# Gate logits of the last block on VectorE, and twelve hidden items ahead instead of eight

**Profile.** One profiled execution on the slowest core, in us unless ns is written; L12 is line 12 of the kernel. 1 busy time (PEld: TensorE's weight loads), 2 busy tenths in 40 slices (PEclk: granted clock), 3 DMA queues, 4 the chain that ended last, 5 costly groups with the idle time before them and its releaser, 6 DMA issues.

```text
span 1836.3 us, 30908 instructions
## 1 busy us (share of the span) xinstructions
PE 1694.4 (92%) x10037; PEld 1352.7 (74%) x10038; DVE 992.4 (54%) x1773; ACT 563.5 (31%) x850; POOL 187.2 (10%) x263
## 2 busy tenths in 40 slices
PE   5999998888879999999999999999999999988795
PEld 4998888887776777777777778666677777776584
DVE  7999999998863301111165665744304323435236
ACT  2135677888880100000010111334200000014342
POOL 4000000000001100000000000000000000336653
PEclk8999999999999999999999999989999999999798
DMA  4103344554569444454444446700273344533365
GB/s 97 1 34 128 142 172 184 205 206 191 223 240 353 135 143 146 139 171 150 136 128 122 130 134 157 188 1 0 69 261 109 124 125 125 151 115 104 110 185 180
DMA packets 137065, 262.27 MB, mean 143 GB/s; under 512 B 22252, under 2 KB 74751, under 8 KB 136750
## 3 DMA queue, kind: packets, MB, share of 16 engines
q1 hardware_dynamic: 116968, 237.54, 39.8%
q0 software_dynamic: 5808, 14.70, 2.2%
q10 hardware_dynamic: 14230, 9.29, 1.7%
HBM read 161.65 MB, written 108.09 MB: 147 GB/s over the span
## 4 chain that ended last, share of the span: by engine, by line
issue 55%; PE 26%; ACT 7%; DVE 5%; POOL 2%; another core or an unknown queue 1%; DVEq 1%; DMA 1%; ACTq 1%; SPq 0%; POOLq 0%
PE ps L2179 12%; PE ps L2180 4%; PE ps L2210 4%; ACT wide L882 4%; ACT ps L826 3%; PE ps L2416 2%; PE ps L2432 2%; POOL routed_tokens L1225 1%; DVE act_c L1404 1%; PE ps L2424 1%; PE ps L2408 1%; DVEq L1848 0%; ACTq L869 0%; PE ps L2078 0%
## 5 line engine op out<-in xcount | busy, mean ns | idle before, releaser
L2210 PE MATMUL ps<-wide 128*128 128x320 f32 (+1 forms) x2000 | 532.2, 426 | 0.0
L2210 PEld LDWEIGHTS ps<-wide 128*128 128x128 f32 x2000 | 378.6, 190 | 141.8 <-ACT act_c L1016 0.3
L2179 PE MATMUL ps<-early,act_c 128*128 128x200 bf16 x2400 | 297.0, 253 | 47.8 <-ACT ps L826 27.1
L2179 PEld LDWEIGHTS ps<-early,act_c 128*128 128x128 bf16 x2400 | 221.4, 98 | 62.5 <-issue 61.3
L2210 PE MATMUL ps<-wide,act_a 128*128 128x320 f32 (+1 forms) x1000 | 264.4, 426 | 2.3 <-ACTq L914 1.7
L2210 PEld LDWEIGHTS ps<-wide,act_a 128*128 128x128 f32 x1000 | 189.8, 190 | 75.5 <-issue 3.5
L882 ACT COPY wide<-ps 128x832 f32<-128x832 f32 x200 | 169.9, 850 | 129.8 <-PE ps L2180 128.1
L826 ACT ACTIVATE ps<-wide 128x832 f32 (+1 forms) x200 | 173.4, 868 | 41.7 <-ACT wide L882 33.3
L1404 DVE TENSOR_TENSOR act_c<-act_a,pair_tab 128x3072 bf16<-128x3072 bf16 x98 | 169.7, 1751 | 19.7 <-PE ps L2180 19.7
L1532 DVE TENSOR_TENSOR wide<-ps,rows 128x1280 f32<-128x1280 f32 x10 | 14.9, 1492 | 268.2 <-PE ps L2227 268.2
L2179 PE MATMUL ps<-act_a,act_c 128*128 128x200 bf16 x1152 | 140.2, 251 | 13.2 <-ACT ps L826 5.6
(11 more groups left out here) (268 smaller groups left out, 1829.5 us busy)
## 6 DMA issues: line engine op xcount, KB each, us to landing
wide<-weight_matrix SPq DMA_DIRECT2D x90, 800.0 KB, 4.5
wide<-count_matrix SPq DMA_DIRECT2D x45, 800.0 KB, 4.5
weight_matrix<-wide SPq DMA_DIRECT2D x60, 480.0 KB, 2.5
count_matrix<-wide SPq DMA_DIRECT2D x60, 480.0 KB, 2.6
weight_matrix<-wide SPq DMA_DIRECT2D x20, 560.0 KB, 2.7
count_matrix<-wide SPq DMA_DIRECT2D x20, 560.0 KB, 2.7
wide<-weight_matrix SPq DMA_DIRECT2D x20, 400.0 KB, 3.7
routed_tokens<-in_x_dram SPq DMA_DIRECT2D x2, 3072.0 KB, 30.6
```

The costliest lines, as they stand in the source:

```text
L2179: nc.tensor.matmul(weights, hot_parts[:, slot % PART_SLOTS, part, two, :, k], hot_key[mask_slot][:, mask_two, 0:WCOLS, k], start=False, st ...
L2210: i = nc.tensor.matmul(ps[:, 2 * sub + h, 0:n], features[:, q * QUADS + t, h * P:(h + 1) * P], moving, start=q == 0 and t == 0, stop=q == ...
```

**Timings so far.**

- time, median: 1837.45 us
- profiled execution, its own time: 1838.04 us
- span of the profiled execution: 1836.3 us
- TensorE busy: 1694.4 us (92%)
- VectorE, ScalarE busy: 992.4 us (54%), 563.5 us (31%)
- TensorE's mean granted clock, whole span: 0.979
- TensorE busy and granted clock, 1190 to 1200 us: 8.82 of 10 us, 0.80
- TensorE busy and granted clock, each window of 10 us from 1210 to 1250: 10.00 of 10 us, 1.00

**Computes.**

```python
x = x + gnn(layernorm(x))          # two rounds of (x + A x) W, layer norm, gelu; then a projection
# the feed-forward layer, on layernorm(x):
all_out = experts_mlp(x, eW1, eb1, eW2, eb2, eW3, eb3)   # 4 experts: 256 -> 128 -> 64 -> 256, relu
shared = shared_mlp(x, sW1, sb1, sW2, sb2, sW3, sb3)     # 256 -> 256 -> 128 -> 256, relu
gates = softmax(x @ gW + gb)                             # 4 logits for a node
topv, topi = top_k(gates, 2)
topw = softmax(topv)
x = x + shared + sum(all_out[topi] * topw)
x = x + gcn(layernorm(x))          # its features are scaled by the node's degree (dinv) first
x = x + moe(layernorm(x))
```

**Patch.** Three things change. AHEAD goes from 8 to 12, in the loop and in the first blocks. The gate logits of the last block are made on VectorE by 20 multiply-and-reduce instructions instead of 20 small matmuls; 9 of them stand before the gating of block 0 and 11 behind it, and ScalarE's two exponentials of that block follow item 11 of block 1. And at the end of pass 2 ScalarE copies the last sums before the first exponential of the block before, not after it. The gates of block 1 are split before the logits' second run.

```diff
@@ -103,7 +103,7 @@
 OPERANDS = (0, 3, 2)
 PRODUCTS = 3
 ITEMS = 18
-AHEAD = 8
+AHEAD = 12
 
 NORMS = 1 + 5 * SUPERS
 
@@ -218,7 +218,6 @@
         expert_w1 = early_at(2560, EXPERTS, KD, EH1)
         expert_w2 = early_at(3584, EXPERTS, EH2)
         expert_w3 = early_at(3840, PAIRS, D)
-        gate_w = early_at(4352, KD, EXPERTS)
         moe_w2 = early_at(0, KD, MOES * D)
 
         shared_b1, shared_b2 = cols[:, 0:2], cols[:, 2:3]
@@ -602,7 +601,7 @@
             part = slice(h * EH2, (h + 1) * EH2)
             weight_loads += [(expert_w3[part, :, :], a["L0_ffn_eW3"].rearrange("(q h) p n -> h p q n", h=2)[h]),
                              (expert_b2[part, :], a["L0_ffn_eb2"].rearrange("(q h) p -> h p q", h=2)[h])]
-        weight_loads += [(gate_w, split_rows(a["L0_ffn_gW"])), (gate_rows[:, :], a["L0_ffn_gb"].partition_broadcast(P)),
+        weight_loads += [(gate_rows[:, :], a["L0_ffn_gb"].partition_broadcast(P)),
                          (shared_b1, column(a["L0_ffn_sb1"])), (shared_b2, column(a["L0_ffn_sb2"])),
                          (expert_b1, a["L0_ffn_eb1"].rearrange("e p -> p e"))]
         weight_loads += [(router[:, k, :], a["L1_ffn_router_w"].rearrange("e (k p) -> k p e", p=P)[k]) for k in range(KD)]
@@ -979,16 +978,6 @@
                 act.wait_ge(side_taken[k], STEPS[k] + s * STEPS[k] + step + 1)
                 act.sem_inc(norm_kept, 1)
 
-            def last_norm_transposed(s):
-
-                act.wait_ge(side_ready[1], s * STEPS[1] + 4)
-
-                act.wait_ge(norm_kept, 1 + s)
-                act.copy(z_t[:, :, :], halves_ps(4)).then_inc(side_taken[1], 1)
-                act.wait_ge(side_taken[1], STEPS[1] + s * STEPS[1] + 4)
-                act.sem_inc(side_operand[1], 1)
-                act.copy(act_a_t[:, :, nodes(s)], z_t[:, :, :]).then_inc(norm_kept, 1)
-
             def second_layer(s, before, last=False):
                 if before is not None:
                     gelu_second(before)
@@ -997,10 +986,9 @@
                 if before is not None:
                     norm_transposed(1, before, 3, act_a_t)
 
+                    if last:
+                        take_sums(1, s, 1)
                     exponential(2 * before, EXPERTS)
-                if last:
-                    take_sums(1, s, 1)
-                if before is not None:
                     exponential(2 * before + 1, EXPERTS)
                 if not last:
                     take_sums(1, s, 1)
@@ -1029,11 +1017,11 @@
                 hidden_items(0, range(8, 11))
                 gelu_transposed(s)
                 hidden_items(0, range(11, ITEMS))
-                hidden_items(1, range(0, 5))
-                last_norm_transposed(s)
-                hidden_items(1, range(5, 6))
+                hidden_items(1, range(0, 6))
+                norm_transposed(1, s, 3, act_a_t)
+                hidden_items(1, range(6, 9))
                 take_gate_rows(0)
-                hidden_items(1, range(6, AHEAD))
+                hidden_items(1, range(9, AHEAD))
                 exponential(2 * s, EXPERTS)
                 exponential(2 * s + 1, EXPERTS)
 
@@ -1597,21 +1585,26 @@
             def ffn_logits_of(s):
 
                 gate = ffn_logit
-                for n in range(SUPER * EXPERTS):
+                ffn_products(range(SUPER * EXPERTS))
+                dve.tensor_tensor(gate, gate, gate_rows[:, :].unsqueeze(1).broadcast_to([P, SUPER, EXPERTS]), ALU.add)
+                dve.drain()
+                softmax_in(gate, EXPERTS)
+
+            def ffn_products(which):
+
+                for n in which:
                     dve.tensor_tensor_reduce(gate_products[:, n % PRODUCTS, :], z[:, n // EXPERTS, :], gate_cols[:, :, n % EXPERTS], 1.0, 0.0, ALU.mult, ALU.add, accum_out=logit[:, n:n + 1])
                     if n % PRODUCTS == PRODUCTS - 1:
                         dve.drain()
                 dve.drain()
+
+            LOGITS_FIRST = 3 * PRODUCTS
+
+            def last_ffn_logits():
+
+                gate = ffn_logit
+                ffn_products(range(LOGITS_FIRST, SUPER * EXPERTS))
                 dve.tensor_tensor(gate, gate, gate_rows[:, :].unsqueeze(1).broadcast_to([P, SUPER, EXPERTS]), ALU.add)
-                dve.drain()
-                softmax_in(gate, EXPERTS)
-
-            def last_ffn_logits(s):
-
-                gate = ffn_logit
-                dve.wait_ge(side_ready[1], s * STEPS[1] + 5)
-                dve.tensor_tensor(gate, ps[:, 7, 0:SUPER * EXPERTS].rearrange("p (t e) -> p t e", t=SUPER),
-                                  gate_rows[:, :].unsqueeze(1).broadcast_to([P, SUPER, EXPERTS]), ALU.add).then_inc(side_taken[1], 1)
                 dve.drain()
                 softmax_in(gate, EXPERTS)
 
@@ -1787,7 +1780,7 @@
 
             split_gates(0)
             second_layer(SUPERS - 1, SUPERS - 2)
-            last_ffn_logits(SUPERS - 1)
+            ffn_products(range(LOGITS_FIRST))
 
 
             def apply_gates(s):
@@ -1813,8 +1806,9 @@
                 split_gates(s + 1)
 
             apply_gates(0)
+            next_gates(0)
+            last_ffn_logits()
             ffn_weights_of(SUPERS - 1)
-            next_gates(0)
             ffn_residual(0)
             with dve.Fori(1, SUPERS - 1) as s:
                 enter(s - 1, 10)
@@ -2373,16 +2367,17 @@
             hidden_items(0, range(11, 13))
             side_step(1, SUPERS - 1, 2)
             hidden_items(0, range(13, ITEMS))
-            hidden_items(1, range(0, 5))
+            hidden_items(1, range(0, 6))
             side_step(1, SUPERS - 1, 3)
-            hidden_items(1, range(5, 6))
-            begin(1, SUPERS - 1, 4)
-            logits(gate_w, EXPERTS).then_inc(side_ready[1], 1)
+            hidden_items(1, range(6, 8))
+            hidden_items(1, range(8, 9))
+            pe.wait_ge(side_taken[1], STEPS[1] * (SUPERS + 1))
             gate_rows_of(0)
-            hidden_items(1, range(6, 7))
+            hidden_items(1, range(9, 10))
             broadcasts(0, (0, 1))
-            hidden_items(1, range(7, AHEAD))
+            hidden_items(1, range(10, 11))
             broadcasts(0, (2, 3))
+            hidden_items(1, range(11, AHEAD))
             ffn_output(0)
             with pe.Fori(1, SUPERS - 1) as s:
                 ffn(s, AHEAD, s + 1)
```

**Effect.** Change in run time: +0.44%.

The changed kernel takes 1846.75 us against 1838.9 us for the kernel before (medians of 8 runs each); the ratio is 1.0044, with a 95% interval of 1.0033 to 1.0055. It is 0.44% slower.

What follows compares the result with a forecast made beforehand. TensorE was taken to bound the stretch; 9 us gained less 6.3 and 4.7 lost made about 2 us slower, plus 3 us for clock: 1842.5 us, likely 1836.5 to 1848, slower by over 0.2% at 0.58.

Steps and rivals of the forecast that it cites:

- TensorE about 9 us ahead by the end of block 0's output: End of pass 2 through block 0's output: gains together put TensorE about 9 us ahead.
- its four terms: Up to block 0's output: sums copied earlier about 2.1 us, logits 2.37, low clock avoided 3.2 and about 2.
- The logits, 2.37 us of TensorE: Last block's gate logits: moving them off TensorE takes 2.37 us of work from it.
- six items instead of five: TensorE's short norm wait is covered, so no low clock from 1196 to 1206 us: 3.2 us, about 2 before.
- about 2.1 us from the earlier copy of the last sums: End of pass 2: of 2.46 us waiting and half clock over 20 matmuls, about 2.1 us gained; VectorE then limits.
- Block 1 idle for 1.4 and then 4.9 us: TensorE idles about 1.4 us behind ScalarE's exponentials, then near 4.9 us; first residual some 4.5 us late.
- VectorE's times: Twenty products take about 12.3 us of VectorE; second run of eleven ends near 1206, softmax near 1211.
- 2.3 us of idle in each of two steady blocks: Four items no longer precede the scaling: ScalarE waits 2.4 us, TensorE about 2.3, in two blocks 4.7 us.
- The clock, put at 3 us in all: New idle times, as long as the one that cost clock before, lower TensorE's clock: 3 us more.
- The other side, 1832 us: ScalarE's norm waits shorter, clock holds: about 5 us of gain left, 1832 us; faster by over 0.2% had 0.14.
- The sum of the terms: Whole change: 9 - 6.3 - 4.7, about 2 us slower, plus 3 us for the clock.

**Why the prediction was right.**

The prediction was 1842.5 us, likely between 1836.5 and 1848, and slower as the likeliest side. The kernel took 1846.75 us and is 0.44% slower, by 6 to 10 us (7.9 between the medians).

The main cause of the outcome is the twelve items ahead together with ScalarE's order. (An item is a piece of the next block's hidden layers, which TensorE makes into one of three accumulator banks and ScalarE empties with a relu.) Between a block's output and ScalarE's scaling for the next layer, which needs that block's norm, four items fewer are left for ScalarE to relu; it reaches the scaling early and waits, TensorE fills its three banks and stops, and its clock falls behind the stop. With twelve instead of eight items in the kernel before, and nothing else changed, the time went from 1838.6 to 1844.9 us. With the whole change, but ScalarE scaling four items later, it was 1834.8 us. And with the rest of the change at eight items ahead it was 1836.2 us. Twelve ahead so costs about 10.6 us in the presence of the rest (1846.75 - 1836.17), and the rest alone gains about 3 (a ratio of 0.9986; the stretch from the end of pass 2's stream to the end of the feed-forward layer's last output is 155.50 us against 159.34).

The parts do not add up: alone, twelve ahead costs 6.3 us and not 10.6. The difference lies mostly in block 1, between the outputs of blocks 0 and 1. It takes 27.11 us before, 27.76 with twelve ahead alone, 29.64 with the rest alone and 33.88 with both, for the second run of eleven gate products on VectorE makes the norm of block 0 late just where ScalarE now waits for it.

Point by point:

- TensorE about 9 us ahead by the end of block 0's output: right, and 1.8 us small (its four terms, unrounded, give 9.7). From the end of pass 2's stream the changed kernel ends that output 6.3 us earlier, with four more items (4.47 us) made, so 10.8 us ahead. The logits, 2.37 us of TensorE, left its path, and the granted clock of the windows from 1190 to 1210 us is 1.00 instead of 0.80 and 0.68. The reason given for the clock, six items instead of five to cover a short wait for a norm, is not enough: with these six items but eight ahead, TensorE waited 0.81, 1.15 and 0.81 us around block 0's gating, the clock from 1200 to 1210 us was 0.70, and the lead was 4.9 us. The items that twelve ahead puts between the gating's matmuls belong to it.
- Of it about 2.1 us from the earlier copy of the last sums: nearly. 1.5 us were there when the next transposes began (19.11 us after the stream's end instead of 20.61). The prediction took VectorE as the next limit but did not see that ScalarE's table load (1.28 us, once done while it waited) now stands between the copies and the exponential, which puts the exponential off to 1157.03, 0.7 us behind the end of VectorE's subtraction at 1156.35. That this delay is the missing 0.6 us fits the rows; no run tried it. The Trainium skill, "ScalarE: Activation LUTs", section "What ACT_TABLE_LOAD costs", gives about 1283 ns for the load; the trace agrees with 1.28 us.
- Block 1 idle for 1.4 and then 4.9 us, 6.3 in all: 2 us too small, and divided wrongly. From the end of output 0 to the start of output 1 the changed kernel needs 27.24 us against 18.92 before, 8.3 more. Of these, 2.80 and 1.74 us are idle, and between them lies a stretch at half clock, in which three items took 6.11 us instead of 3.50; idle and stretch are 7.2 us together. VectorE's times were met: counted from the end of pass 2's stream, the second run of products ended within 0.3 us of the time foretold, and the softmax within 0.5 us. What was mis-sized is TensorE's lead: it came to the wait more than 1 us sooner, so that the first residual was 6.2 us late and not 4.5. The two misses, 1.8 us of lead and 2.0 us of loss, cancel, and not by luck: VectorE's chain sets when block 1 goes on, so what TensorE gains before it, it waits there. The prediction's own terms put the start of output 1 at 80.0 us after the stream's end (59.27 - 9 + 4.47, then 18.92 + 6.3); it began at 80.23. With the eleven products left out, block 1 was 6.2 us shorter.
- 2.3 us of idle in each of two steady blocks, because four items no longer run between output and scaling: right, 2.06 us of idle measured, and 2.35 us of the interval when the clock is kept up. When the wait was filled with other matmuls it was all that was left of the loss.
- The clock, put at 3 us in all: right in kind, near in size. Each steady block lost 1.67 us more by the low clock (29.58 us with the wait idle, 27.91 with it filled), 3.3 in both; in block 1 it cost nothing. The Trainium skill, "TensorE: Matmul & The Clock Gate", section "HAM oscillation — how this bites in real kernels", describes a loop whose long wait for data comes back in every round and throttles TensorE each time, so that every round starts slow. The waits here are shorter than in its example, 2.06 us; in both steady blocks of the changed kernel the trace still shows what it describes (0.83 in each window), but without the second run of products such a wait left the clock at 1.00 in one of the two blocks.
- The other side, 1832 us if the waits were shorter and the clock held: it did not come here, but 1834.8 us came as soon as ScalarE was given other work ahead of that wait. The waits for the norm and the clock behind them were the right place to look, though the waits were not shorter but covered.

The sum of the terms was 5 us slower; the stretch that the change touches shows 5.8, of the 7.9 us between the medians. The remaining 2 us are open. 5.8 us lie just under the interval of the ratio (6.1 to 10.1 us), and in the profiled execution the changed kernel reaches the end of pass 2's stream 2.65 us later. All of this is already there when the first transposes (`ps<-ident,wide`) start, at 922.87 us before and 925.52 after, before any changed instruction has run but the loads of the weights. All six profiled executions with the logits on VectorE reach it at 1154.4 to 1155.4 us, the kernel with twelve items ahead alone at 1153.65, the kernel before at 1152.27. Whether that is a cost of the change or chance was not tried. Behind the stretch, where the kernels do not differ, the eight profiled executions take between 522.4 and 528.1 us, so a few us between single executions outside the stretch show nothing. The point of 1842.5 us was low by 4.25 us: 1.45 because the kernel before has a median of 1838.9 us in eight runs and not 1837.45, 0.8 in the terms, and these 2.

**What to carry to other kernels.**

Work done ahead is taken from somewhere: look up what it used to cover there. Here four items stood, unnoticed, between an output and an engine's wait for that output's norm; moved ahead, they left a wait of 2 us in every round, on an engine that must also empty the accumulator banks. When an engine has both to free buffers and to wait for a slow chain, put enough buffer-freeing work ahead of the wait in its program; reordering it was worth 12 us where the whole change was worth -8.

When a change has several parts, time them apart, and do not expect them to add up. Here one constant, twelve instead of eight, cost 6 us alone and over 10 us beside the other parts, which alone gained about 3.

**What the runs showed of the hardware.**

The same wait does not always lower the clock. After 2.80 us of idle in block 1 the clock fell to 0.50 in the changed kernel, and stayed at 1.00 in the two kernels that differ from it only further on (one with ScalarE's scaling four items later, one with five added matmuls in the waits of the steady blocks). After 2.06 us in the steady blocks it fell both times in the changed kernel; without the second run of products it fell after 2.07 us and stayed up after 2.06; with twelve items ahead alone it stayed up after 2.28 us and fell after 2.07 us. So the length of the wait alone does not decide, and a price for it in a steady block should be a range from zero to 1.7 us.

In these runs a low clock cost time only where TensorE was what everything waited for. In block 1 of the changed kernel the clock was at half from 1216 to 1222 us, and in the kernel with the added matmuls it was at 1.00 over the same work; yet output 1 began 80.23 us after the end of pass 2's stream in both cases (46.35 + 33.88 and 46.36 + 33.87), since ScalarE's scaling, bound by VectorE's norm, ended the wait. The other way round, with eight items ahead from block 2 on, the clock was high before that wait and low behind it, and five items there took 3.75 us longer than at full clock: here, a low clock ahead of a wait that something else ends was free, and behind the wait it was not.

ScalarE loaded its table as soon as the work ahead of the load was done, while the data of the exponential were still missing: in the changed kernel the load of 1.28 us started at 1202.02 us, right behind the last relu, and ScalarE then waited 6.37 us more, so the load cost nothing. Behind the last copies of pass 2 the same load was not hidden, as the data were there before it ended.
